# A quantised macaron block: another order inside the feed-forward's pair, and z of three groups made during the feed-forward's last pairs

## The diff under test

The order of the operations in a pair is another one on VectorE, ScalarE and GpSimd; the first two pairs of each phase keep the old order under the names `..._edge_pair`. For groups 0 to 2 the z work is spread over the pairs from number 12 on: ScalarE makes z (as scale times x plus a shift, which GpSimd makes with the new `pool_z_shift`), VectorE makes the low part in halves, and the statistics are taken in halves. In the first phase the last 22 pairs are unrolled on these three engines. TensorE's program is the same.

```diff
@@ -284,6 +287,13 @@
         def has_next(s, last):
 
             return not (last and s // GT >= NG - 1)
+
+        Z_EARLY = 3
+        Z_PAIR = [NP - 20 + 5 * g for g in range(Z_EARLY)]
+
+        def tail_pairs(first, n):
+
+            return n if first else 22
 
         def has_z(s, last):
 
@@ -473,15 +483,16 @@
                     sp_pair(k, k % 2, first=(k == 0), x2=(k > 0))
                 else:
                     sp_h_T(2 * k - 1, (2 * k - 1) % 4)
-                    sp_z_T(k - (NP - 2))
                     sp_h_T(2 * k, 2 * k % 4)
+                if k - 9 in Z_PAIR:
+                    sp_z_T(Z_PAIR.index(k - 9))
             sp_h_T(NT - 1, 3)
 
             sp_keys_z(0)
             for q in range(NT):
                 b, s = q // TB, q % TB
                 g = q // GT + 2
-                if s % GT == 1 and g % NG != 1 and g < B * NG:
+                if s % GT == 1 and g % NG != 1 and Z_EARLY <= g < B * NG:
                     sp_z_T(g)
                 sp_p_T(b, s, 0)
                 sp_p_T(b, s, 1)
@@ -557,7 +568,15 @@
             nc.gpsimd.wait_ge(z_ve, g + 1)
             nc.gpsimd.tensor_tensor(zrs, zve, half_neg[:], ALU.pow).then_inc(z_rs, 1)
             nc.gpsimd.wait_ge(z_rs, g + 1)
+            if g >= 1:
+                nc.gpsimd.wait_ge(z_z, g)
             nc.gpsimd.tensor_tensor(zru, zrs, x_up[:], ALU.mult).then_inc(z_ru, 1)
+
+        def pool_z_shift(g):
+
+            nc.gpsimd.tensor_tensor(znu, zrs, x_down[:], ALU.mult).then_inc(z_nu, 1)
+            nc.gpsimd.wait_ge(z_nu, g + 1)
+            nc.gpsimd.tensor_tensor(znm, zmv.rearrange("p (t c) -> p t c", c=2)[:, :, 0], znu, ALU.mult).then_inc(z_nm, 1)
 
         def pool_z_lo(g):
 
@@ -590,7 +609,7 @@
                     pool_x_y(NP + q)
 
 
-        def pool_pair(gp, odd, x3=True, x4=True, z1=False):
+        def pool_edge_pair(gp, odd, x3=True, x4=True, z1=False):
             pool_h_y(2 * gp, 0)
             if x4:
                 pool_x_var(gp + 4, odd)
@@ -603,6 +622,23 @@
                 pool_x_root(gp + 4)
                 pool_x_shift(gp + 4, odd)
 
+        def pool_pair(gp, odd, x3=True, x4=True, z1=False):
+            static = isinstance(gp, int)
+            if x4 and not static:
+                pool_x_var(gp + 4, odd)
+            pool_h_y(2 * gp, 0)
+            if x4:
+                if static:
+                    pool_x_var(gp + 4, odd)
+                pool_x_root(gp + 4)
+            if z1:
+                pool_z_lo(1)
+            pool_h_y(2 * gp + 1, 1)
+            if x3:
+                pool_x_y(gp + 3)
+            if x4:
+                pool_x_shift(gp + 4, odd)
+
         @block.gpsimd
         def _(pool):
             g = nc.gpsimd
@@ -651,18 +687,17 @@
                     for s in range(FIRST, END):
                         pool_slot(B - 1, s, last=True)
                     continue
-                pool_pair(first, 0)
-                pool_pair(first + 1, 1)
-                with pool.Fori(0, (NP - 6) // 2) as i:
+                pool_edge_pair(first, 0)
+                pool_edge_pair(first + 1, 1)
+                with pool.Fori(0, (NP - 2 - tail_pairs(first, 4)) // 2) as i:
                     pool_pair(i * 2 + (first + 2), 0)
                     pool_pair(i * 2 + (first + 3), 1)
-                for k in range(NP - 4, NP):
-                    if not first and k == NP - 4:
-                        pool_z_rstd(0)
-                    pool_pair(first + k, k % 2, x3=(k < NP - 3), x4=(k < NP - 4), z1=(not first and k == NP - 1))
-                    if not first and k == NP - 3:
-                        pool_z_lo(0)
-                        pool_z_rstd(1)
+                for k in range(NP - tail_pairs(first, 4), NP):
+                    pool_pair(first + k, k % 2, x3=(k < NP - 3), x4=(k < NP - 4))
+                    for g in range(0 if first else Z_EARLY):
+                        if k == Z_PAIR[g] + 3:
+                            pool_z_rstd(g)
+                            pool_z_shift(g)
 
 
         def act_hold_wait(k):
@@ -768,6 +802,42 @@
             if start != 0:
                 act_h_fc(gp - 1, 1 - odd)
 
+        def act_pair(gp, p, odd, start=None, x2=True, x3=True, x4=True, z1=False):
+            a = 2 * gp
+            act_silu(a, 0)
+            if start != 0:
+                act_h_n(a - 1, 1)
+            if x4:
+                act_x_mean(gp + 4, p + 4, odd)
+            if start != 0:
+                act_h_c(a - 1, 1)
+            act_silu(a + 1, 1)
+            if start != 0:
+                act_h_fc(gp - 1, 1 - odd)
+            if z1:
+                act_load_table(ACT.Exp)
+            if x4:
+                act_x_squares(gp + 4, p + 4, odd)
+            if x3:
+                act_x_z(gp + 3, p + 3)
+            if x2:
+                act_x_n(gp + 2)
+                act_x_c(gp + 2)
+            act_h_n(a, 0)
+            act_h_c(a, 0)
+
+        def act_z(g, half):
+
+            nc.scalar.wait_ge(z_nm, g + 1)
+            if g >= 1 and not half:
+                nc.scalar.wait_ge(z_lo, g)
+            for t in range(2 * half, 2 * half + 2):
+                i = nc.scalar.activation(zf.rearrange("p (k t c) -> p t k c", k=KT, t=GT)[:, t],
+                                         x_sb[:, (g * GT + t) * D:(g * GT + t + 1) * D].rearrange("p (k c) -> p k c", k=KT),
+                                         ACT.Identity, bias=znm[:, t:t + 1], scale=zru[:, t:t + 1])
+            if half:
+                i.then_inc(z_z, 1)
+
         def act_z_hi(g):
             nc.scalar.wait_ge(z_z, g + 1)
             if not isinstance(g, int) or g >= 1:
@@ -889,19 +959,23 @@
                 if first:
                     act_load_table(ACT.Silu)
                     act.wait_ge(p_lo, NT)
-                act_pair(first, 0, 0, start=0)
-                act_pair(first + 1, 1, 1, start=1)
+                act_edge_pair(first, 0, 0, start=0)
+                act_edge_pair(first + 1, 1, 1, start=1)
                 if not first:
                     for k in range(2, len(X_PARTS)):
                         act.wait_ge(ld_x[k], 16)
-                with act.Fori(0, (NP - 6) // 2) as i:
+                with act.Fori(0, (NP - 2 - tail_pairs(first, 4)) // 2) as i:
                     act_pair(i * 2 + (first + 2), i * 2 + 2, 0)
                     act_pair(i * 2 + (first + 3), i * 2 + 3, 1)
-                for k in range(NP - 4, NP):
+                for k in range(NP - tail_pairs(first, 4), NP):
                     act_pair(first + k, k, k % 2, x2=(k < NP - 2), x3=(k < NP - 3), x4=(k < NP - 4),
                              z1=(not first and k == NP - 1))
-                    if not first and k == NP - 3:
-                        act_z_hi(0)
+                    for g in range(0 if first else Z_EARLY):
+                        for half in range(2):
+                            if k == Z_PAIR[g] + 4 + half:
+                                act_z(g, half)
+                        if k == Z_PAIR[g] + 6:
+                            act_z_hi(g)
                 n = 2 * (first + NP)
                 act_h_n(n - 1, 1)
                 act_h_c(n - 1, 1)
@@ -1094,19 +1168,83 @@
                 dve_x_sd(gp + 3)
             dve_h_q(gp, 0, quad(qd, 2 * odd - 2))
 
-
-        def dve_z_stats(g, col):
-
-            for t in range(GT):
+        def dve_pair(gp, qd, p, odd, start=None, x2=True, x3=True, end=False, adds=False):
+
+            a = 2 * gp
+            dve_h_rin(a, 0)
+            if x2:
+                dve_x_sh(gp + 2)
+            dve_h(a + 1, 1)
+            if start is None:
+                dve_res(gp - 2, odd, 0, p * 2 - 4)
+            if adds:
+                dve_last_add(TB - 2)
+            dve_h_amax(a + 1, 1)
+            if x2:
+                dve_x_sl(gp + 2)
+            dve_h_s(a + 1, 1)
+            if start != 0:
+                dve_h_q(gp - 1, 1, quad(qd, 2 * odd - 3))
+            dve_h_rin(a + 1, 1)
+            if x2:
+                dve_x_g(gp + 2)
+            if x3:
+                dve_x_amax(gp + 3)
+            dve_h_max(gp)
+            if not end:
+                dve_h(a + 2, 0)
+            if x3:
+                dve_x_s(gp + 3)
+            dve_h_pow(gp)
+            dve_h_g(a, 0)
+            dve_h_inv(gp)
+            if x2:
+                dve_x_q(gp + 2, 0, (qd + odd, 1 - odd))
+                dve_x_q(gp + 2, 1)
+            dve_h_sp(gp)
+            if x3:
+                dve_x_rin(gp + 3)
+            dve_h_sd(gp)
+            if not end:
+                dve_h_amax(a + 2, 0)
+            if start is None:
+                dve_res(gp - 2, odd, 1, p * 2 - 3)
+            if adds:
+                dve_last_add(TB - 1)
+            dve_h_sh(gp)
+            if x3:
+                dve_x_sd(gp + 3)
+            if not end:
+                dve_h_g(a + 1, 1)
+            dve_h_sl(gp)
+            if not end:
+                dve_h_s(a + 2, 0)
+            dve_h_q(gp, 0, quad(qd, 2 * odd - 2))
+
+
```

(76 more changed lines are left out.)

## The program it belongs to

```python
# x: (4, 2048, 256) float32
def fp4_linear(x, w):   # blocks of 16: scale = max|x|/6, nearest of the FP4 grid, times scale
    return jnp.einsum('bsk,nk->bsn', fp4_quant_dequant(x), fp4_quant_dequant(w))
def ffn(x):             # 256 -> 704 -> 256
    h = _silu(fp4_linear(x, w_gate)) * fp4_linear(x, w_up)
    return fp4_linear(h, w_down)
def attn(x):            # causal, one head of 256
    scores = jnp.einsum('bqk,bsk->bqs', x @ Wq, x @ Wk) / 16      # masked above the diagonal
    return jnp.einsum('bqs,bsk->bqk', softmax(scores), x @ Wv)
x = x + 0.5 * ffn(_layernorm(x))
x = x + attn(_layernorm(x))
x = x + 0.5 * ffn(_layernorm(x))
```

## The kernel as it stood

| | |
|---|---|
| median of 3 runs | 1239.09 us |
| the profiled execution, its span | 1238.35 us, 1236.2 us |
| busy: TensorE, VectorE, ScalarE, GpSimd | 1163.4, 1004.6, 789.4, 554.7 us |
| idle of TensorE before the gate/up and the down products, whole run | 5.2 and 15.2 us |
| 200 to 300 us (first feed-forward): TensorE, VectorE, ScalarE, GpSimd | 100.00, 99.84, 81.34, 50.15 us |
| 360 to 390 us (its last pairs) | 26.03, 28.79, 14.19, 13.12 us |
| 390 to 420 us | 26.56, 21.09, 12.10, 8.79 us |
| 420 to 470 us (start of the attention) | 44.26, 33.81, 25.72, 21.55 us |
| chain that ended last: TensorE, VectorE, ScalarE | 74%, 13%, 5% |

### Its profile

The page is one execution under the profiler, slowest core; times in us unless marked ns, Lnnn a source line. Parts: engine busy times, 40 slices in busy tenths (PEclk is TensorE's granted clock), DMA queues, the critical chain, the costliest instruction groups (busy, mean ns, idle before and its releaser), DMA issues.

```text
span 1236.2 us, 24519 instructions
## 1 busy us (share of the span) xinstructions
PE 1163.4 (94%) x7765; PEld 758.5 (61%) x7765; DVE 1004.6 (81%) x2809; ACT 789.4 (64%) x1599; POOL 554.7 (45%) x531
## 2 busy tenths in 40 slices
PE   1799999999998799999999999989899999999997
PEld 1366666666665566766676667656566666666664
DVE  6899999999998666466656655564789999999996
ACT  4768888888864355435444544564668888887863
POOL 2444554445444245434543543444344445455441
PEclk9899999999999999999999999999999999999999
DMA  6955544544444456546564656457245555555565
GB/s 214 248 102 85 95 88 91 95 94 84 89 85 91 84 117 112 111 101 109 106 125 99 112 95 127 88 97 120 45 83 112 121 121 110 112 114 108 121 123 113
DMA packets 462741, 134.35 MB, mean 109 GB/s; under 512 B 441297, under 2 KB 461905, under 8 KB 462673
## 3 DMA queue, kind: packets, MB, share of 16 engines
q1 hardware_dynamic: 454928, 125.62, 52.4%
q10 hardware_dynamic: 7744, 7.86, 2.0%
HBM read 11.34 MB, written 8.39 MB: 16 GB/s over the span
## 4 chain that ended last, share of the span: by engine, by line
PE 74%; DVE 13%; ACT 5%; issue 4%; SPq 2%; DMA 1%; POOL 1%; ACTq 0%; DVEq 0%; POOLq 0%
PE ps L1487 32%; PE ps L1448 17%; PE ps L1534 12%; PE ps L1522 9%; DVE arena L1138 2%; PE ps L1507 2%; PE ps L1500 2%; ACT arena L797 2%; DVE arena L1125 1%; DVE arena L1101 1%; ACT arena L789 1%; DVE arena L969 1%; DMA arena<-arena 1%; DVE arena L973 1%; SPq L418 1%
## 5 line engine op out<-in xcount | busy, mean ns | idle before, releaser
L1487 PE MATMUL ps<-wguT,arena 128*128 128x512 f16 (+1 forms) x2304 | 480.0, 363 | 5.2 <-DMA arena<-arena 4.4
L1487 PEld LDWEIGHTS ps<-wguT,arena 128*128 128x128 f16 x2304 | 226.1, 98 | 226.2 <-issue 7.2
L549 POOL TENSOR_TENSOR arena<-arena 128x704 f32<-128x704 f32 x128 | 193.4, 1511 | 253.6 <-DVE arena L982 253.6
L1448 PE MATMUL ps<-wdT,arena 128*128 128x256 f16 x2176 | 261.6, 275 | 15.2 <-DMA arena<-arena 6.6
L1448 PEld LDWEIGHTS ps<-wdT,arena 128*128 128x128 f16 x2176 | 213.5, 98 | 56.5 <-DVE x_sb L1040 10.0
L576 POOL TENSOR_TENSOR arena<-arena 128x128 f16<-128x128 f32 (+7 forms) x64 | 143.9, 2248 | 229.5 <-ACT arena L797 125.5
L806 ACT ACTIVATE arena<-ps,arena,cst 128x128 f16<-128x128 f32 (+7 forms) x64 | 80.5, 1258 | 192.1 <-DVE arena L1143 188.1
L1534 PE MATMUL ps<-arena 128*128 128x256 f16 x1632 | 188.8, 273 | 9.0 <-DVE x_sb L1154 9.0
L1522 PE MATMUL ps<-arena 128*128 128x512 f16 (+3 forms) x960 | 187.4, 347 | 3.5 <-ACT arena L797 3.5
L1534 PEld LDWEIGHTS ps<-arena 128*128 128x128 f16 x1632 | 158.2, 98 | 36.3 <-DVE x_sb L1154 12.4
L727 ACT ACTIVATE arena<-arena 128x704 int16<-128x704 f32 x128 | 100.8, 787 | 112.7 <-POOL arena L549 112.6
(11 more groups left out here) (132 smaller groups left out, 1423.1 us busy)
## 6 DMA issues: line engine op xcount, KB each, us to landing
out_dram<-x_sb SPq DMA_DIRECT2D x32, 256.0 KB, 2.7
x_sb<-in_L_attn_x_dram ACTq DMA_DIRECT2D x3, 2048.0 KB, 9.0
arena<-arena SPq DMA_TRANSPOSE x384, 3.5
arena<-arena SPq DMA_DIRECT2D x8, 256.0 KB, 2.9
arena<-arena SPq DMA_DIRECT2D x4, 512.0 KB, 3.1
x_sb<-in_L_attn_x_dram ACTq DMA_DIRECT2D x1, 1536.0 KB, 7.3
arena<-in_L_ffn_w_down_dram SPq DMA_DIRECT2D x1, 704.0 KB, 8.1
arena<-in_L_ffn_w_gate_dram SPq DMA_DIRECT2D x1, 640.0 KB, 4.4
```

Of the source, the lines that this page charges most:

```text
L549: g.tensor_tensor(hy[u].rearrange("p (j b) -> p b j", j=BL), h[u].rearrange("p (b j) -> p b j", j=BL), hri[u].unsqueeze(2).to_broadcast([P ...
L1448: i = nc.tensor.matmul(ps_dn[w % 2], hT[w][:, c * P:(c + 1) * P], wdT[:, k, :], start=(s == 0), stop=(s == len(DOWN_STEPS) - 1))
L1487: i = nc.tensor.matmul(psf[:, 1536 * u + lo:1536 * u + hi], xv[:, u, xl, kt, :], wguT[:, wl, lo // P:hi // P, kt, :], start=(s == 0), stop ...
```

## Expected

TensorE was taken to bound the steady feed-forward; the gain was z-work waits and slow blocks, 1.07 + 2.57 + 1.40 + 3.45 + 1.1 = 9.6 us, giving about 9.5 us: 1229.5 us, 8 times in 10 between 1224 and 1238.

## Measured

Run time stayed within half a per cent, down by 0.38%.

The changed kernel takes 1232.51 us (median of 11 runs, 1230.39 to 1236.01), the kernel before in the same runs 1237.22 us (1236.03 to 1239.17). The ratio is 0.9962, with a 95% interval of 0.9952 to 0.9971: 4.7 us faster, half of the 9.5 us that were forecast.

A forecast was written before the change was run, and what follows sets the result against it.

The forecast's parts named there:

- the steady pairs are bound by TensorE and gain nothing by themselves: Steady feed-forward, both phases: TensorE has no idle time from 200 to 300 us, so the new order alone shortens no pair.
- the new order frees about 0.8 us of VectorE a pair: Steady pairs: reductions and PSUM reads go under GpSimd's products, so about 0.8 us of VectorE per pair comes free.
- the operation named: VectorE's 88-column product at line 1004: 1.05 us beside GpSimd's product, where the next operation of its size takes 0.24 us.
- what comes free pays for the z work: Moved z work costs VectorE some 4 us per group, 0.8 us a pair over five pairs, about what the order frees.
- The 9.6 us of waits at the end of the feed-forward and the start of the attention: TensorE's waits and slow blocks from z work on the last four pairs and attention's start: 1.07 + 2.57 + 1.40 + 3.45 + 1.1.
- 2.5 us of slow blocks: Lower-clock losses behind TensorE's waits: 1.40 us on a block of 3.43 for 2.03, about 1.1 us on six products.
- a microsecond: Smaller waits at the feed-forward's end and attention's start: they may add or keep a microsecond beside the 9.6 us.
- I expect little new idle time of TensorE: Last twenty pairs: freed VectorE time about covers the z work and ScalarE has room, so little new TensorE idle time.
- The strongest way to the other side: Nothing comes free on VectorE, z work overruns some fifteen pairs by 0.8 us each: about 1242 us; slower given 0.11.

## Afterwards

### Why the prediction was right in direction and twice too large

The forecast was 1229.5 us, a gain of 9.5 us; measured were 1232.51 us, 4.7 us less than before. **The main cause of the gain is that the z work of the first three groups left the end of the feed-forward, where TensorE waited for it; the main cause of its being half is the order of the queue that issues the transposes.** The third z group's four transposes stood ahead of that of the last h tile, which was issued 5.5 us after it was ready. TensorE idled 2.98 us, and the next three blocks took 2.67, 0.85 and 3.42 us instead of 2.02, 0.50 and 2.76, 1.66 us more, at a granted clock of 0.83 of full speed from 410 to 420 us, down to 0.50 from 416 to 418 us. Together that is 4.6 us. With nothing changed but those four transposes moved behind the last of h, that wait was gone, the granted clock there was 1.00, and the kernel took 1228.01 us, 4.5 us less.

- **That the steady pairs are bound by TensorE and gain nothing by themselves: right.** The new order alone took 1237.81 us, 1.0002 of before (0.9992 to 1.0012), though VectorE's busy time from 200 to 300 us fell from 99.84 to 94.10 us. No gain came from the second feed-forward phase: from the attention's eighth tile to the end the profiled execution took 766.2 us before and 765.6 us after the change.
- **That the new order frees about 0.8 us of VectorE a pair: right for the operation named, a little less in all.** The 88-column product went from 1.049 to 0.244 us; VectorE's busy time fell by 0.6 us a pair.
- **That what comes free pays for the z work: right, and it is the reason for the order.** The forecast put the z work at some 4 us of VectorE a group, 0.8 us a pair; it took 3.3 us a group, 0.66 us a pair (for the three groups twelve statistics of 0.42 us, twelve aggregations of 0.16 us and six subtractions of 0.69 us, and 0.2 us of small ones), just over the 0.6 us that came free. The z work's new place without the new order took 1239.17 us, 1.0002 of before: VectorE was busy for all of the 110 us from 250 to 360 us, and TensorE waited there for residual adds (VectorE's adding of the down product to x) up to 1.11 us at a time, 2.7 us in all. With both, the waits for residual adds in those pairs come to 0.19 us. Neither half gains anything as it stands, both together 0.4%. The new place without the new order also had the late last transpose in it, 2.81 us of waiting and 1.65 us of a slow block; without the new order but with that put right nothing was run.
- **The 9.6 us of waits at the end of the feed-forward and the start of the attention: gone, and more with them.** Before, TensorE's waits from 365 to 460 us were 0.33, 1.07, 2.57, 1.17, 0.96, 1.32, 1.01, 0.76, 3.45 and 0.52 us, 13.2 us in all, and three blocks behind waits took 3.0 us more than their kind (3.43 for 2.02, 4.04 for 3.73, 2.72 for 1.46): 16.1 us. The forecast took 1.07, 2.57 and 3.45 of the waits and 2.5 us of slow blocks, and called the other waits "a microsecond"; they were 6.1 us. Three of those, and one of the slow blocks, in the kernel before:

```profile
386.31 4.04 PE L1487 MATMUL ps<-wguT,arena 128*128 128x512 f16 x18
...
400.20 2.02 PE L1448 MATMUL ps<-wdT,arena 128*128 128x256 f16 x17 [1.17 <-DMA arena<-arena]
405.78 2.03 PE L1448 MATMUL ps<-wdT,arena 128*128 128x256 f16 x17 [0.96 <-DVE x_sb L1040]
...
417.54 2.76 PE L1500 MATMUL ps<-arena,m_sb 128*128 128x512 f16 x12 [1.32 <-DVE x_sb L1040]
```

- **The step that failed: "I expect little new idle time of TensorE".** It weighed the load of VectorE and ScalarE, and put the queue of the transposes at nothing. The changed kernel has 9.6 us of waits and 1.7 us of slow blocks in the same part of the program, 11.2 us: 6.5 us of waits for DMA (0.23, 0.18, 0.98, 2.08 and 2.98), 2.9 us at the start of the attention (0.61, 1.41, 0.23, 0.68; what made these was not tested) and 0.2 us for residual adds. 16.1 less 11.2 is 4.9 us; that part of the program got 4.7 us shorter. So two errors went opposite ways: 6.5 us more came free than the sum of 9.6 us said, and 11.2 us came in that it put near nothing. That the time still lay within the range is in part luck. The rows for this were at hand: the four transposes of one z group held the queue for 6.2 and 5.3 us before the change too, and the diff gave them their place in it (line 418 issues them before the change, line 428 after it; lines 373 and 383 issue those of h, and line 1104 makes the quantised h).

```profile
390.02 6.24 SPq L418 DMA_TRANSPOSE arena<-arena  x4
396.37 4.57 SPq L373 DMA_TRANSPOSE arena<-arena  x2
401.55 5.25 SPq L418 DMA_TRANSPOSE arena<-arena  x4
```

A tile of h that becomes ready in that time waits for all four. The wait of 2.08 us at 362.87 us in the changed kernel came about so: that h was ready at 354.56 us, and its transpose was issued at 359.14, behind those of the second z group.

```profile
352.55 6.49 SPq L428 DMA_TRANSPOSE arena<-arena  x4
353.67 0.89 DVE L1104 TENSOR_TENSOR arena<-arena 128x1408 f16<-128x1408 f16 x1
...
359.14 1.42 SPq L383 DMA_TRANSPOSE arena<-arena  x1
```

- **The strongest way to the other side, that the z work overruns VectorE in fifteen pairs: did not come.** What it costs to put the z work there with nothing freed shows with the new place alone, in the old order: 1239.17 us, 6.7 us more than the whole change (5.0 us by the two ratios), about what the change brings.

### What to carry to other kernels

Work moved under a full engine is free only if each engine and each queue it touches has room at that place: here VectorE needed a new order first, and the transposes needed another place in their queue, and each of the two was worth about the whole measured gain (5.0 and 5.3 us by the ratios, where the change itself brought 4.7). Read a queue that is issued in order like an engine: list what each entry waits for and when its result is wanted, and put what is wanted late behind what is wanted soon. Judge two halves of a change together where one makes room and the other uses it, for alone both can measure as nothing.

### What the runs showed of the hardware beyond that

A transpose held its issuing queue almost equally long whatever its size: from 250 to 420 us in the changed kernel 1.27 us in the median for z (4 blocks of 128 by 128; 1.26 to 2.34 us, 12 transposes) and 1.39 us for h (11 blocks; 1.37 to 1.64 us, 30 transposes). So four small ones delayed the next by 5.5 us. They could have been issued from another engine's queue instead; that was not tried. On that the Trainium skill, "DMA: Bandwidth & Descriptors", section "Silent corruption: two transposing streams in flight at once", says that transposes issued by two engines must not be in flight together; no run here shows it.

TensorE's clock fell behind short waits: after 2.98 us of idle time its granted clock was 0.50 of full speed, the lower of its two levels, from 416 to 418 us and 1.00 again from 420 us, the first block behind the wait at 2.67 us instead of 2.02; in the kernel before, after 2.57 us of idle time, it was 0.52 from 385 to 387 us, and the same kind of block took 3.43 us. After the wait of 2.08 us at 362.87 us the block took its usual 2.02 us.

The wait between VectorE and GpSimd went both ways: GpSimd's product on two columns took 0.671 us on average in the old order, where it met VectorE's products on 1408 columns, and 0.214 us in the new one. From 80 to 200 us all 11 of them before the change began during such a product and ended 0.05 to 0.06 us behind it.
